# Joined mix, norm and projection stage: a new timetable of half-tile steps, one fill bank, and products read one step after they are made

## The diff under test

The same operations are done, in another order over the steps. The 13 fills share one PSUM bank and take one step each, with the key and value weights first; before, two fills stood in one step, in four banks. Keys and values begin at step 5, not 8. The query and gate products of a chunk, two per `project` before, stand alone, one every second step (the last chunk's one per step, in two alternating banks), and ScalarE empties each in its step and VectorE one step later. The mixing moves from the middle of VectorE's list of a step to its head, and the entries within a step are in another order on the other engines too. `tanh_g` goes; both curves use `exp_q`. In the part of `fill` left out, `bank(n)` becomes `bank`.

```diff
@@ -1249,7 +1249,7 @@
         yk = sb("yk", [P, 2, TOP, D])
         bn, shift = sb("mx_bn", [P, NT, 6]), sb("mx_shift", [P, NT])
         xn = sb("mx_xn", [P, 2, 2, D])
-        exp_q, tanh_g = sb("exp_q", [P, 2, 512]), sb("tanh_g", [P, 2, 512])
+        exp_q = sb("exp_q", [P, 2, 512])
         chi, clo = sb("ch", [P, 2, KT, P], F32R), sb("cl", [P, 2, KT, P], F32R)
         minus, exp_k, keys = sb("minus", [P, 2, D]), sb("exp_k", [P, 2, D]), sb("keys", [P, 2, D])
         vals = sb("vals1", [P, 2, KT, 2, P + 1])
@@ -1267,27 +1267,27 @@
             sem("kv_" + n) for n in ("rows_set", "ch_ready", "cl_ready", "kv_ready", "exp_ready"))
         keys_ready, vals_ready, summed, sums_ready = (sem("kv_" + n) for n in ("keys_ready", "vals_ready", "summed", "sums_ready"))
         kept = [sem("kept0"), sem("kept1")]
-        q_ready, q_exp_ready, q_done = (sem("q_" + n) for n in ("ready", "exp_ready", "done"))
-        g_ready, tanh_ready, gate_done = (sem("g_" + n) for n in ("ready", "tanh_ready", "gate_done"))
+        projected, clipped, curved, out_done = (sem("q_" + n) for n in ("projected", "clipped", "curved", "out_done"))
 
         turn = lambda p: c.ps[:, p % 2, :].rearrange("p (n k w) -> p n k w", n=2, k=KT)
-        bank = lambda n: c.ps[:, 4 + n % 4, :]
+        bank = c.ps[:, 7, :]
         kv = lambda u: c.ps[:, 2 + u % 2, :]
         total = c.ps[:, 4:6, 0:2 * (P + 1)].rearrange("p k (e n) -> p k e n", e=2)
-        q_bank, g_bank = c.ps[:, 6, :], c.ps[:, 7, :]
+        out_bank = lambda n: c.ps[:, 6 + (n % 2 if n >= 4 * (CH - 1) else 0), :]
         halves = lambda ap: ap.rearrange("p (k n) -> p k n", k=KT)
         pair = lambda p: slice(2 * p, 2 * p + 2)
         four = lambda ch: slice(4 * ch, 4 * ch + 4)
 
         BANKS, HT = 13, HID // P
         HALF = TOP // 2
-        STEPS = 2 * NT + 12
-        fill_at = lambda n: n // 2
-        kv_at = lambda u: 8 + 3 * u // 2
+        STEPS = 2 * NT + 15
+        FILLS = (3, 4, 0, 1, 2, 5, 6, 7, 8, 9, 10, 11, 12)
+        fill_at = lambda n: n
+        kv_at = lambda u: 5 + 3 * u // 2
         later = lambda at, by: lambda k: at(k) + by
         stats_at = lambda ch: 8 * ch + 7
-        pair_at = lambda p: 8 * (p // 2) + 9 + p % 2
-        out_at = lambda n: 8 * (n // 2) + 12 + 2 * (n % 2)
+        pair_at = lambda p: 8 * (p // 2) + 10 + p % 2
+        out_at = lambda n: 8 * (n // 4) + 13 + (2 * (n % 4) if n < 4 * (CH - 1) else n % 4)
         block = ctx.enter_context(nc.Block())
 
         @block.gpsimd
@@ -1340,7 +1340,7 @@
 
             def weight_low(n):
                 dve.wait_ge(wh_ready, n + 1)
-                nc.vector.tensor_tensor(c.WL[:, n, :], bank(n), c.WH[:, n, :].bitcast(F32), ALU.subtract).then_inc(wl_ready, 1)
+                nc.vector.tensor_tensor(c.WL[:, FILLS[n], :], bank, c.WH[:, FILLS[n], :].bitcast(F32), ALU.subtract).then_inc(wl_ready, 1)
 
             def mix(half):
                 t = half // 2
@@ -1388,18 +1388,18 @@
                                         heads.to_broadcast([P, KT, 2, HEADS_HALF]), ALU.mult).then_inc(sums_ready, 1)
 
             def feature(n):
-                dve.wait_ge(q_exp_ready, n + 1)
-                nc.vector.scalar_tensor_tensor(out=c.QF[:, n % 2, 512 * (n // 2):512 * (n // 2) + 512], in0=q_bank, scalar=0.0,
-                                               in1=exp_q[:, n % 2, :], op0=ALU.max, op1=ALU.add).then_inc(q_done, 1)
-
-            def gate(n):
-                dve.wait_ge(tanh_ready, n + 1)
-                nc.vector.tensor_scalar(c.GATE[:, n % 2, 512 * (n // 2):512 * (n // 2) + 512], tanh_g[:, n % 2, :], 0.5, 0.5,
-                                        ALU.mult, ALU.add).then_inc(gate_done, 1)
-
-            timetable(STEPS, [(BANKS, fill_at, weight_low), (NT, later(kv_at, 2), mask_sums), (NT // 2, later(pair_at, 1), norm_low),
-                              (NT, later(kv_at, -1), context_low), (2 * NT, lambda h: h, mix), (CH, later(stats_at, 1), offset), (CH, stats_at, stats),
-                              (NT, later(kv_at, 1), key), (2 * CH, out_at, feature), (2 * CH, out_at, gate)])
+                m, k, cols = n % 4 // 2, n % 2, slice(512 * (n // 4), 512 * (n // 4) + 512)
+                dve.wait_ge(curved, n + 1)
+                if m == 0:
+                    nc.vector.scalar_tensor_tensor(out=c.QF[:, k, cols], in0=out_bank(n), scalar=0.0, in1=exp_q[:, n % 2, :],
+                                                   op0=ALU.max, op1=ALU.add).then_inc(out_done, 1)
+                else:
+                    nc.vector.tensor_scalar(c.GATE[:, k, cols], exp_q[:, n % 2, :], 0.5, 0.5, ALU.mult, ALU.add).then_inc(out_done, 1)
+
+            timetable(STEPS, [(2 * NT, lambda h: h, mix), (BANKS, fill_at, weight_low), (NT, later(kv_at, 2), mask_sums),
+                              (NT // 2, later(pair_at, 1), norm_low), (NT, later(kv_at, -1), context_low),
+                              (CH, later(stats_at, 2), offset), (CH, stats_at, stats), (NT, later(kv_at, 1), key),
+                              (4 * CH, later(out_at, 1), feature)])
 
         @block.tensor
         def _(pe):
@@ -1412,38 +1412,39 @@
             squares = list(w.square.values())
             up, down = w.up_q[:, :, :].bitcast(F32), w.down_q[:, :, :].bitcast(F32)
 
-            def fill(n):
-                if n >= 4:
-                    pe.wait_ge(wl_ready, n - 3)
+            def fill(at):
+                n = FILLS[at]
+                if at:
+                    pe.wait_ge(wl_ready, at)
...
                 mm.then_inc(bank_ready, 1)
-                if n == 3:
+                if at == 0:
                     pe.wait_ge(lora_ready, 2)
 
             def turn_norm(p):
@@ -1458,7 +1459,7 @@
             def keys_values(u):
                 pe.wait_ge(cl_ready, u + 1)
                 if u == 0:
-                    pe.wait_ge(wl_ready, BANKS)
+                    pe.wait_ge(wl_ready, 2)
                 if u >= 2:
                     pe.wait_ge(vals_ready, u - 1)
                     pe.wait_ge(keys_ready, u - 1)
@@ -1478,19 +1479,20 @@
                 mm.then_inc(summed, 1)
 
             def project(n):
-                cols = slice(512 * (n // 2), 512 * (n // 2) + 512)
-                pe.wait_ge(low_ready, 2 * (n // 2) + 2)
-                for m, out, before, ready in ((0, q_bank, q_done, q_ready), (1, g_bank, tanh_ready, g_ready)):
-                    if n:
-                        pe.wait_ge(before, n)
-                    for k in range(KT):
-                        of = slice(k * D + (n % 2) * P, k * D + (n % 2 + 1) * P)
-                        mm = product(nc, out, (c.WH[:, m, of], c.WL[:, m, of]), (c.XH[:, k, cols], c.XL[:, k, cols]),
-                                     k == 0, k == KT - 1)
-                    mm.then_inc(ready, 1)
-
-            timetable(STEPS, [(BANKS, fill_at, fill), (NT, later(kv_at, 2), total_heads), (2 * CH, out_at, project),
-                              (NT, kv_at, keys_values), (NT // 2, pair_at, turn_norm)])
+                m, cols = n % 4 // 2, slice(512 * (n // 4), 512 * (n // 4) + 512)
+                pe.wait_ge(low_ready, 2 * (n // 4) + 2)
+                if n == 0:
+                    pe.wait_ge(wl_ready, BANKS)
+                if n:
+                    pe.wait_ge(out_done, n if n < 4 * (CH - 1) else n - 1)
+                for k in range(KT):
+                    of = slice(k * D + (n % 2) * P, k * D + (n % 2 + 1) * P)
+                    mm = product(nc, out_bank(n), (c.WH[:, m, of], c.WL[:, m, of]), (c.XH[:, k, cols], c.XL[:, k, cols]),
+                                 k == 0, k == KT - 1)
+                mm.then_inc(projected, 1)
+
+            timetable(STEPS, [(NT, later(kv_at, 2), total_heads), (NT, kv_at, keys_values), (4 * CH, out_at, project),
+                              (BANKS, fill_at, fill), (NT // 2, pair_at, turn_norm)])
 
         @block.scalar
         def _(act):
@@ -1506,7 +1508,7 @@
 
             def weight_high(n):
                 act.wait_ge(bank_ready, n + 1)
-                nc.scalar.copy(c.WH[:, n, :], bank(n)).then_inc(wh_ready, 1)
+                nc.scalar.copy(c.WH[:, FILLS[n], :], bank).then_inc(wh_ready, 1)
 
             def rstd(ch):
                 act.wait_ge(stats_ready, 4 * ch + 4)
@@ -1549,23 +1551,20 @@
                 nc.scalar.activation(exp_k[:, u % 2, :], minus[:, u % 2, :], ACT.Exp, scale=-1.0).then_inc(exp_ready, 1)
 
             def curves(n):
-                act.wait_ge(q_ready, n + 1)
+                act.wait_ge(projected, n + 1)
                 if n >= 2:
-                    act.wait_ge(q_exp_ready, n - 1)
-                nc.scalar.activation(below[:, n % 2, :], q_bank, ACT.Relu, scale=-1.0)
-                act.wait_ge(g_ready, n + 1)
-                if n >= 2:
-                    act.wait_ge(gate_done, n - 1)
-                nc.scalar.activation(tanh_g[:, n % 2, :], g_bank, ACT.Tanh, bias=c.half_bg[:, n % 2:n % 2 + 1],
-                                     scale=0.5).then_inc(tanh_ready, 1)
```

(30 more changed lines are left out.)

## The program it belongs to

```python
...
x = x + jnp.tanh(g_xattn[0]) * _L0_xattn_ref(_layernorm(x), ctx_2048, ctx_2048)
x = x + jnp.tanh(g_ffn[0]) * _L0_ffn_ref(_layernorm(x), ...)      # mixture of experts, top 6
x = x + jnp.tanh(g_xattn[1]) * _L1_xattn_ref(_layernorm(x), ctx_2048, Wq, Wg, bg, Wkv, Wo)
x = x + jnp.tanh(g_ffn[1]) * _L1_ffn_ref(_layernorm(x), ...)      # 4-bit weights and LoRA

def _L1_xattn_ref(query, kv, Wq, Wg, bg, Wkv, Wo):
    q = query @ Wq.T
    gate = jax.nn.sigmoid(query @ Wg.T + bg)
    k, v = jnp.split(kv @ Wkv.T, 2, axis=-1)
    # feature_map(t) = t + 1 where t > 0, else exp(t); per head, 16 heads
    kv_summary = jnp.einsum('bhsd,bhse->bhde', feature_map(k), v)
    k_sum = feature_map(k).sum(axis=-2)
    z = 1.0 / (jnp.einsum('bhld,bhd->bhl', feature_map(q), k_sum)[..., None] + EPS)
    attn = jnp.einsum('bhld,bhde->bhle', feature_map(q), kv_summary) * z
    return attn * gate @ Wo.T
...
```

## Baseline

| | before |
|---|---|
| time, median of 3 runs | 861.88 us (860.56 to 865.44) |
| time of the profiled execution | 864.73 us |
| its span | 863.0 us |
| mean granted TensorE clock | 0.88 of full |
| PE busy | 696.3 us (81%) |
| DVE busy | 538.1 us (62%) |
| ACT busy | 404.9 us (47%) |
| POOL busy | 331.3 us (38%) |

### Its profile

The page is one execution under the profiler, slowest core; times in us unless marked ns, Lnnn a source line. Parts: engine busy times, 40 slices in busy tenths (PEclk is TensorE's granted clock), DMA queues, the critical chain, the costliest instruction groups (busy, mean ns, idle before and its releaser), DMA issues. The chain is left out here.

```text
span 863.0 us, 15177 instructions
## 1 busy us (share of the span) xinstructions
PE 696.3 (81%) x4249; PEld 487.2 (56%) x4250; DVE 538.1 (62%) x1373; ACT 404.9 (47%) x754; POOL 331.3 (38%) x420
## 2 busy tenths in 40 slices
PE   2699999984677579999999987967576659599997
PEld 1344444433455468778888765545354446477775
DVE  4768998956879675555555546366565518854442
ACT  2699999974335314343334333144545511442321
POOL 4725332204243356565666526776565000110000
PEclk9899999996799869999999996558696869889999
DMA  5223222203890026776666982333333125000001
GB/s 195 86 75 112 84 85 77 74 2 102 212 252 1 2 85 197 175 240 214 165 168 171 147 141 80 103 114 121 107 123 114 43 64 145 2 1 24 24 3 46
DMA packets 90033, 90.09 MB, mean 104 GB/s; under 512 B 30784, under 2 KB 75664, under 8 KB 89984
## 3 DMA queue, kind: packets, MB, share of 16 engines
q1 hardware_dynamic: 78352, 58.13, 22.0%
q0 software_dynamic: 11344, 31.34, 15.4%
q10 hardware_dynamic: 288, 0.00, 0.0%
HBM read 59.94 MB, written 29.49 MB: 104 GB/s over the span
## 5 line engine op out<-in xcount | busy, mean ns | idle before, releaser
L1056 POOL DMA_INDIRECT xg<-xn_dram,token_of x127 | 121.3, 955 | 91.0 <-PE ps L1104 81.9
L393 ACT ACTIVATE probs<-ps 128x1024 f32<-128x1024 f32 x128 | 129.0, 1021 | 10.0 <-PE ps L341 3.2
L1300 POOL DMA_INDIRECT yk<-y_dram,slot x96 | 97.0, 1010 | 63.5 <-DVE X L1351 26.4
L1113 PE MATMUL ps<-gate_up_w,xt 128*128 x508 | 109.6, 340 | 12.2 <-issue 8.4
L1113 PEld LDWEIGHTS ps<-gate_up_w,xt 128*128 128x128 f32 x508 | 83.9, 199 | 26.3 <-issue 16.2
L1155 DVE COPY xt<-ps 128x256 f32<-128x256 f32 x127 | 53.8, 424 | 71.5 <-PE ps L1104 71.5
L355 PE MATMUL ps<-probs,vals 128*32 128x256 f32 x1024 | 81.4, 391 | 0.1
L341 PE MATMUL ps<-q,k_head 128*128 128x256 f16 x512 | 77.8, 275 | 2.6 <-ACT probs L393 1.6
L1128 PE MATMUL ps<-down_w,ht 96*128 x254 | 78.4, 392 | 0.2 <-ACT y L1145 0.2
L1145 ACT COPY y<-ps 128x256 f32<-128x256 f32 x127 | 47.2, 372 | 57.4 <-PE ps L1128 57.3
L1139 ACT ACTIVATE silu<-ps 128x96 f32<-128x96 f32 x127 | 31.8, 250 | 89.1 <-PE ps L1113 89.1
(11 more groups left out here) (262 smaller groups left out, 1546.9 us busy)
## 6 DMA issues: line engine op xcount, KB each, us to landing
y_dram<-y SPq DMA_DIRECT2D x127, 128.0 KB
sums_dram<-sums SPq DMA_DIRECT2D x16, 272.0 KB, 2.2
sums_in<-sums_dram SPq DMA_DIRECT2D x16, 272.0 KB, 3.0
split_dram<-split SPq DMA_DIRECT2D x16, 256.0 KB, 2.1
k<-split_dram SPq DMA_DIRECT2D x64, 64.0 KB, 1.9
q<-split_dram SPq DMA_DIRECT2D x64, 64.0 KB, 1.9
gate_up_w<-L_ffn_wg SPq DMA_DIRECT2D x16, 192.0 KB, 4.4
gate_up_w<-L_ffn_wu SPq DMA_DIRECT2D x16, 192.0 KB, 4.6
```

The costliest lines, as they stand in the source:

```text
L393: nc.scalar.activation(probs[:, w, :, :, :], scores(w % 2), ACT.Exp, scale=ALPHA).then_inc(exped, 1)
L1056: pool.indirect_dma_start(out=xg[:, b % RING, :], out_offset=None, in_=xn_dram, in_offset=bass.IndirectOffsetOnAxis(ap=plan.token[:, b:b + ...
L1113: mm = nc.tensor.matmul(gate_up(r), xt[:, r % RING, k, :], w.gate_up[:, bass.ds(e, 1), k, :].rearrange("p a f -> p (a f)"), start=(k == 0) ...
L1300: pool.indirect_dma_start(out=yk[:, t % 2, k, :], out_offset=None, in_=y_dram, in_offset=bass.IndirectOffsetOnAxis(ap=plan.slot[:, t, k:k ...
```

## Expected

In-order lists set the pace, with fills at half clock ahead. The 21 us price up to step 13 cancels the 21 us gain behind it; 861.9 minus 4 for the tail, under 1 off for rounding, gives 857.5 us, range 843 to 873.

## Measured

New time over old: 1.0095, so slower.

The changed kernel takes 868.83 us (median of 13 runs, 862.64 to 873.06) against 861.17 us for the kernel before, run beside it (median of 13, 857.92 to 865.44). The ratio is 1.0095, with a 95% interval of 1.0075 to 1.0116: slower by about 1%. The profiled execution took 866.37 us, with a span of 864.7 us; the one of before was 864.73 and 863.0. These two lie closer together than the medians, in part because the expert layer ahead of the stage, whose code is the same in both, ended 4.5 us earlier in the changed kernel's execution: the first mixing starts at 524.10 us in it and at 528.64 in the one of before. So the stages are compared from their own first mixing.

The account below looks back on a forecast made before the run.

Parts of the forecast that it names:

- The later-read products: Steps 13 to 31: each product read a step later makes 18 steps take about 66 us instead of 87, gaining 21.
- The fills in one bank: First mixing to step 13: exposed copies and subtractions put step 13 at 613 us instead of near 592, costing 21 us.
- The eight steps 5 to 13: Steps 5 to 12, each with a fill, its emptying, and keys and values: taken as 66 us.
- The exposed round trip: Steps 5 to 12: emptying a fill, with what follows on VectorE, adds 2.6 us exposed in each step.
- Steps 0 to 5: First stretch of fills, their start tied to the gathers: step 5 was estimated at 547 us.
- The two ends of the estimate for the eight steps: Steps 5 to 12: 53 us at full clock, 81 us at half clock.
- The price: Up to step 13: 21 us lost to one-bank fills and to the mixing at the head of VectorE's list.
- The mixing at the head of VectorE's list: First fills: this place ties them to the gathers; counted within the 21 us price, with no size of its own.
- The tail from the last mixing to the last gate: End of the stage, 24.9 us: loses its one-bank round trip, with 2.26 us of idle, so about 4 us less.
- The sum: Whole kernel: price of 21 us uses up gain of 21, leaving the tail's 4 us; forecast 857.5 us.
- the strongest to the slower side: Steps 5 to 12: clock stays at 0.50, they take 81 us, kernel 873 us; slower overall had chance 0.33.

## Review

### Why the prediction was wrong

The prediction was 857.5 us, a gain of about 4, with 843 to 873 us as its range; the kernel went from 861.2 to 868.8 us, inside the range but to the other side.

**The main cause of the slowdown** is that, in steps that now also hold keys and values, the copy on ScalarE and the subtraction on VectorE of a weight bank stand in the same step of the timetable as the fill that makes it. TensorE comes to the fill only behind its other work of the step, and the keys, the sums and the next mixing stand behind the copy and the subtraction in the strict order of the lists. With those two entries moved one step later, and nothing else, the changed kernel took 834.9 us, 2.6% less than the kernel before beside it, where it had been 1% more. The stretch between the mixings of steps 5 and 13 fell from 71.3 to 35.4 us, VectorE's wait for those copies in it from 45.0 to 6.4 us, and TensorE's idle time from 18.0 to 3.0 us. The other 21 us are TensorE's busy time, 53.3 us at a mean granted clock of 0.60 against 32.5 at 0.92, for nearly the same matrix products (147 and 138 records).

Before the change, fill, copy and subtraction also stood in one step, and it cost little. There TensorE's list of a step began with its fills, four banks let it run ahead, and the last fill was emptied (559.6 us) before keys and values began in step 8. Which of the three kept it cheap was not tried apart. VectorE's wait for the copies from step 0 to 13 of the kernel before:

```profile
DVE WL L1343 <- ACT WH L1509: 12.1, 4, 3.9
```

The steps of the prediction, one by one:

- *The later-read products make the steps behind the fills quick, 66 us from step 13 to 31 instead of 87.* The size was right, 66.3 against 89.1 us, the cause in the main. With the weights' part put back (two fills a step in four banks, keys and values from step 8), the kernel took 837.5 us, 22.6 less than the 860.1 of the kernel before beside it, and this stretch 71.2 us. So 17.9 of the 22.8 us gained there belong to the later-read products together with the new order of the lists, and 4.9 to key and value work that begins three steps earlier.
- *The fills in one bank cost 21 us up to step 13.* This step failed; the cost was 30.0 us (91.1 against 61.1 us from the first mixing). It is a sum of three misses. The eight steps 5 to 13 took 71.3 us, not 66. The exposed round trip was not what was too small there: 2.6 us a step were put down for it, and TensorE was idle for 2.2. What was too small was TensorE's own work, 45.2 us in the sum (66 less eight times 2.6) and 53.3 in the trace, as a clock about midway between half and full was taken and 0.60, nearer to half, was granted. Steps 0 to 5 took 19.9 us, not 18.4. And the kernel before was set 2.3 us too slow, as its step 13 was extended at 4.85 us a step (63.4 us) and not read from the trace (61.1 us). The two ends of the estimate for the eight steps, 53 us at full clock and 81 at half, do not quite fit each other either: they leave 1.7 and 2.9 us a step for keys and values, which is not one to two.
- *The price was laid to the one bank.* That was wrong in kind. With two banks and the lists as changed the kernel took 873.0 us and TensorE was idle for 18.4 us of the eight steps all the same; with the one bank, and the copy and the subtraction one step later, it took 834.9.
- *The mixing at the head of VectorE's list ties the first fills to the gathers.* The tie is there, but no cost of it shows by itself: in the two kernels in which the copy and the subtraction stand one step later, with one bank and with two, the first five steps also take 20 us with TensorE busy for under 5, and these are the fastest (834.9 and 833.0 us). With two fills a step again and nothing else put back, the changed kernel took 860.4 us, a ratio of 1.0014 and not 1.0095.
- *The tail from the last mixing to the last gate gets 4 us shorter.* It got 1.4 us shorter, 24.9 to 23.4. The round trip through the one bank did shrink: TensorE's wait for it before the last chunk's second half fell from 2.26 to 0.75 us, and from the last chunk's first product to the last gate it is 9.3 us instead of 13.7. About 1.4 us of that is the clock, as seven products of the second half started 0.43 us apart before and 0.23 apart in the changed kernel. But a query and two gate products of the chunk before now stand in the tail, and their curves stand ahead of the norm in ScalarE's list, so that first product starts 14.1 us after the last mixing instead of 11.2. The changed kernel's timeline shows it (start, us, engine, line), with the wait of the second half at 700.75:

```profile
688.07 0.69 ACT L1562 ACTIVATE exp_q<-ps,half_bg 128x512 f32<-128x512 f32 x1
688.66 1.08 ACT L1527 ACTIVATE mx_xn<-X,mx_shift,rstd 128x256 f32<-128x256 f32 x2
...
691.88 0.69 ACT L1562 ACTIVATE exp_q<-ps,half_bg 128x512 f32<-128x512 f32 x1 [0.81 <-PE ps L588]
692.46 1.08 ACT L1527 ACTIVATE mx_xn<-X,mx_shift,rstd 128x256 f32<-128x256 f32 x2
...
695.65 0.29 PEld L586 LDWEIGHTS ps<-XH,WH 128*128 128x128 f32 x1 [1.64 <-DVE XL L1365]
...
700.75 0.47 PE L586 MATMUL ps<-XH,WH 128*128 128x512 f32 x1 [0.75 <-DVE QF L1394]
...
704.54 0.43 DVE L1397 TENSOR_SCALAR GATE<-exp_q 128x512 f32<-128x512 f32 x1 [0.98 <-ACT exp_q L1562]
```

The Tanh of an old product (688.07, 691.88) each time precedes the norm of two tiles (688.66, 692.46).

- *The sum.* 30.0 less 22.8 less 1.4 is 5.8 us, against 7.7 between the medians. The stretches come from one execution of each kernel, and these were not at their medians: the one of before took 3.6 us more than its median, the changed kernel's 2.5 us less. Where the remaining 2 us lie is not known. The prediction had set 21 against 21. Two large terms of opposite sign cancelled, and an error of 9 us in one turned the result. The way that it named as the strongest to the slower side, the clock at 0.50 in steps 5 to 12, 81 us for them and 873 us for the kernel, is what happened in kind; the clock was at 0.60 and the steps took 71.3 us. That the range still held the time is luck in part: the price was 9 us too small and the tail gave 2.6 us too little, and only a wide range, 15 us either way, took this in.

The Trainium skill, in "TensorE: Matmul & The Clock Gate", section "Architectural detail: the array is 16× 32×32, not 1× 128×128", has ScalarE and VectorE as strict first-in, first-out engines. The trace agrees: VectorE's mixing at 585.90 us started only behind the subtraction that had waited 5.74 us, and no wait for a gather stands before it.

### What to carry to other kernels

In a timetable that engines run in order, look at every product and ask in which step its reader stands. A maker and a reader in the same step can add the whole round through the engines to each such step, above all where the maker stands behind other work in its own list and other work waits behind the reader, and even if the same change has removed such a round elsewhere. Here, moving two entries by one step was worth about 30 us (the ratios 1.0095 and 0.9743 of 860 us), and a second bank without that was worth nothing (1.0151). Where a change has two parts of 20 to 30 us and opposite sign, run or at least cost each alone: the sum of both says little. And read the stretches of the kernel before from the trace, not from a mean step.

### What the runs showed of the hardware that was not expected

- TensorE's clock. In the kernel before it stayed at 0.50, the lower of its two levels (1.2 GHz), from 535 to 556 us with TensorE busy in all 21.00 us of it. In the kernel with one bank and the copies one step later, where key and value products alternate with the same kind of fills, it was at 0.92 in the mean over steps 5 to 13. That alternation alone does not raise it, as in the changed kernel, with the same alternation but waits in between, it was at 0.60. The Trainium skill, "TensorE: Matmul & The Clock Gate", section "What's actually happening", has the low clock as the default, which activity releases. The low clock of 0.50 in steps 0 to 5, where TensorE is mostly idle, agrees with it. The 21 us without a gap at 0.50 do not, if busy records are taken as activity, and here the measurement decides: what was busy in them were 128x128 products with the identity and products over 16 rows.
- In steps 5 to 13, less idle time came with a higher clock, not a lower one: 18.0 us idle at 0.60 in the changed kernel, 2.5 us at 0.84 and 3.0 us at 0.92 in the kernels with the copies one step later, with two banks and with one. So the late copies took away both the waits and the slow matrix products. Which causes which was not separated, and idle time is not the whole of it, as the 21 us without a gap at 0.50 in the kernel before show.
